# First gate projection from scaled rows with a second pass for the shift, and loads, stores and norms in another order

**Profile.** How to read it: one execution, slowest core, us unless ns; L and a number is a source line. 1 busy time by engine, 2 the same in 40 slices (tenths; PEclk the granted TensorE clock), 3 DMA queues, 4 the chain that set the end, 5 groups by cost and what they waited for, 6 DMA issues and landing times.

```text
span 881.1 us, 13191 instructions; the slowest of 8 cores (876.0 to 881.1 us)
## 1 busy us (share of the span) xinstructions
PE 791.4 (90%) x4028; PEld 371.5 (42%) x4028; DVE 517.7 (59%) x1030; ACT 311.9 (35%) x726; POOL 97.1 (11%) x153
## 2 busy tenths in 40 slices
PE   3489789899999997668979999999999999999997
PEld 1134444454455443324424444444444444444443
DVE  6585659878658744447757126784237842377422
ACT  3244474376546634337313301333003430044100
POOL 5135002300000141201203000000000000000000
PEclk9989899999999999779999999999999999999999
DMA  8999985786465699998499714113221132200021
GB/s 250 267 306 213 258 177 152 139 253 159 94 232 143 167 207 199 246 181 148 73 215 169 119 44 144 52 49 72 84 74 57 49 73 84 80 5 1 25 77 66
DMA packets 88469, 119.00 MB, mean 135 GB/s; under 512 B 48081, under 2 KB 48337, under 8 KB 88402
## 3 DMA queue, kind: packets, MB, share of 16 engines
q1 hardware_dynamic: 69248, 73.42, 31.5%
q0 software_dynamic: 18576, 44.57, 24.7%
q10 hardware_dynamic: 578, 0.18, 0.1%
HBM read 113.95 MB, written 16.78 MB: 148 GB/s over the span
## 4 chain that ended last, share of the span: by engine, by line
PE 61%; DMA 16%; DVE 9%; SPq 5%; issue 4%; ACT 3%; DVEq 0%; POOL 0%; ACTq 0%; POOLq 0%
PE pb L785 25%; PE pb L834 22%; PE pb L696 7%; DMA xres<-L_attn_X 6%; DMA x_scratch<-xres 4%; SPq L394 4%; DMA slot<-wmod_T 3%; PE pb L685 3%; DMA wvf<-L_attn_Wv 2%; PE pb L767 2%; DVE row L1178 1%; DMA wk<-Wk_by_head 1%; SPq L363 1%; DVE chain L1247 1%; ACT junk L938 1%
## 5 line engine op out<-in xcount | busy, mean ns | idle before, releaser
L834 PE MATMUL pb<-hT,w1q 128*128 128x512 bf16 x1024 | 225.3, 381 | 8.1 <-DVE xres L1276 6.3
L785 PE MATMUL pb<-w2q,act 128*128 128x512 bf16 x1024 | 221.7, 379 | 2.1 <-DVE t L1387 2.1
L1056 ACT ACTIVATE u<-pb,be_c 128x512 bf16<-128x512 f32 x128 | 87.8, 689 | 233.9 <-PE pb L834 228.7
L834 PEld LDWEIGHTS pb<-hT,w1q 128*128 128x128 bf16 x1024 | 100.0, 98 | 130.9 <-issue 13.2
L785 PEld LDWEIGHTS pb<-w2q,act 128*128 128x128 bf16 x1024 | 100.1, 98 | 123.1 <-issue 2.5
L1387 DVE SCALAR_TENSOR_TENSOR t<-u,ap_c,pb 128x512 f32<-128x512 bf16 x128 | 95.5, 746 | 36.1 <-ACT u L1056 35.1
L1412 DVE TENSOR_TENSOR t<-pb,gb 128x512 f32<-128x512 f32 x32 | 22.1, 692 | 148.9 <-PE pb L785 148.9
L767 PE MATMUL pb<-wo,gT 128*128 128x512 bf16 x256 | 64.3, 396 | 16.6 <-DVE xres L1276 15.2
L1391 DVE TENSOR_SCALAR act<-t,vecs_sb 128x512 bf16<-128x512 f32 x128 | 62.4, 487 | 14.4 <-DVE t L1387 0.9
L696 PE MATMUL pb<-hT,wq 128*128 128x512 bf16 x256 | 63.8, 394 | 5.7 <-DVE qring L1220 2.8
L696 PE MATMUL pb<-hT,wk 128*128 128x512 bf16 x256 | 62.3, 387 | 0.0
(11 more groups left out here) (133 smaller groups left out, 794.8 us busy)
## 6 DMA issues: line engine op xcount, KB each, us to landing
row<-wmod_T POOLq DMA_DIRECT2D x32, 512.0 KB, 7.7
slot<-wmod_T SPq DMA_DIRECT2D x16, 512.0 KB, 19.5
xres<-L_attn_X SPq DMA_DIRECT2D x32, 256.0 KB, 5.0
x_scratch<-xres SPq DMA_DIRECT2D x32, 256.0 KB, 5.3
slot<-x_scratch SPq DMA_DIRECT2D x16, 512.0 KB, 6.2
w1q<-L_ffn_W POOLq DMA_DIRECT2D x32, 256.0 KB, 13.3
w2q<-L_ffn_W POOLq DMA_DIRECT2D x32, 256.0 KB, 14.2
xres<-x_scratch SPq DMA_DIRECT2D x32, 256.0 KB, 3.1
```

The lines of the kernel that those rows point to most:

```text
L785: mm = tensor.matmul(p[:, :], act[:, fk, c * 128:(c + 1) * 128], w2[fk // 8][:, fk % 8, half * 512:(half + 1) * 512], start=(first and fk ...
L834: mm = tensor.matmul(p[:, :], w1[q][:, dk, f * 128:(f + 1) * 128], hT0[:, dk, :], start=(dk == 0), stop=(dk == 7))
L1056: scalar.activation(u_b[n % 2][:, :], bank(key)[:, :], AF.Sin, bias=be_c[:, fk:fk + 1], scale=0.1).then_inc(s_sin, 1)
```

**Old kernel.**

| | before |
|---|---|
| time, median of 3 | 885.18 us |
| profiled execution, its own time | 882.76 us |
| its span on the slowest core | 881.1 us |
| spans of the 8 cores | 876.0 to 881.1 us |
| mean granted TensorE clock of the cores | 0.969 to 0.977 |
| TensorE busy | 791.4 us (90%) |
| VectorE busy | 517.7 us (59%) |
| ScalarE busy | 311.9 us (35%) |
| GpSimd busy | 97.1 us (11%) |
| DMA | 119.00 MB, mean 135 GB/s |

**Computes.**

```python
mod = (silu(c) @ wmod).reshape(8, 6, 1, 1024)
sa, ca, ga, sb, cb, gb = mod[:, 0], ..., mod[:, 5]
ga = (2*(ga >= 0) - 1) * max(abs(ga), 0.25)          # gb likewise
h = layernorm(x) * (1 + ca) + sa
q, k, v = h @ Wq, h @ Wk, h @ Wv                     # 8 heads of 128
ret = (q @ k.T / sqrt(128) * decay) @ v              # per head, causal, decay gamma_h ** (n - m)
y = (ret - mean(ret)) * rsqrt(var(ret) + 1e-6)
x = x + ga * (silu(h @ W_G) * y @ W_O)
h = layernorm(x) * (1 + cb) + sb
z = h @ W1 + b1                                      # [2048, 4096]
imag = wi * sin(theta + 0.1*z)
x = x + gb * (relu(z + (cos(theta)*wr + sin(theta)*wi) * imag * 0.1) @ W2 + b2)
```

**Modification.** The modulation rows are streamed as eight ca rows and then eight sa rows, not in pairs. G of tile 0 is accumulated from rows that are only scaled (in `hT1`), and a second pass adds the shift by multiplying a spread sa column (`sa_b`) with the same weights; V of tile 0 uses rows that are scaled and shifted, as before. X and x2 row tiles are issued between the stores of residual tiles, not ahead of them. GpSimd issues the gb rows earlier, W1 block by block as V, G and the heads of tile 3 proceed, and W2 block by block as the first W1 pass proceeds. The norm of tile 1 is computed in pieces over more heads, k of tile 0 is copied earlier, `av` of tile 0 comes behind the k projection, and in the tails of tiles it comes one step later. In the last stage gated b2 is added to the loaded x2 tile before the W2 result is there.

```diff
...
-STREAM = []
-for _dk in range(8):
-    STREAM += [("ca", _dk), ("sa", _dk)]
+STREAM = [("ca", dk) for dk in range(8)] + [("sa", dk) for dk in range(8)]
 N_EARLY = len(STREAM)
...
     for k in range(8):
-        place[("gb", k)] = (2, 3, 0, 1, 0, 1, 8, 9)[k]
+        place[("gb", k)] = (2, 3, 0, 1)[k % 4]
     table, count = {}, [0] * 12
...
     return (first if j < 8 else second), (j % 8) // 4, j % 4
-HT_STEP = [[], [], [], [], [], [0, 1], [2, 3, 4], [5, 6, 7]]
+HT_STEP = [[], [], [], [], [], [], [0, 1, 2], [3, 4, 5, 6, 7]]
 MOD_STEP = [[], [], [0], [1], [2, 3], [4], [5, 6], [7]]
...
     junk = at("junk", A + 31744, [128, 4, 128], BF16)
+    sa_b = at("sa_b", A + 28672, [128, 8, 128], BF16)
     hT0 = at("hT0", 163840, [128, 8, 512], BF16)
...
         s_ca1 = sem("s_first_scale_column_ready")
+        s_hc = sem("s_h0_scaled")
+        s_sab = sem("s_first_shift_spread")
         s_wvf = [sem(f"s_wvf{k}_loaded") for k in range(8)]
...
                 transposed(2)
-                for c in range(4):
-                    issue(("x", 12 + c))
                 for g in range(8):
...
                     res_store(g)
+                    if g % 2 == 0:
+                        issue(("x", 12 + g // 2))
                 for n in (14, 15):
...
                 transposed(3)
-                for i in range(4):
-                    issue(("x2", i))
                 for g in range(8):
...
                     res_store(8 + g)
+                    if g % 2 == 0:
+                        issue(("x2", g // 2))
                 for n in (22, 23):
...
                 transposed(4)
-                for i in range(4, 8):
-                    issue(("x2", i))
                 for g in range(8):
...
                     res_store(16 + g)
+                    if g % 2 == 0:
+                        issue(("x2", 4 + g // 2))
                 for n in (30, 31):
...
                     gpsimd.dma_start(w2[q][:, f, :], W2_h[fk * 128:(fk + 1) * 128, :]).then_inc(s_w2[q], 16)
-                def w2_quarter(q):
-                    for f in range(8):
-                        w2_block(q, f)
                 gpsimd.memset(ones[:, :], 1.0).then_inc(s_ones, 1)
...
                     row_load("gb", k)
-                wait_full(gpsimd, ("vg", 3, 7))
+                for k in range(4, 8):
+                    summed("gb", k - 4)
+                    row_load("gb", k)
                 for dk in range(8):
+                    wait_full(gpsimd, ("vg", 3, 7 + dk))
                     w1_block(0, dk)
-                for k in range(4, 6):
-                    summed("gb", k - 2)
-                    row_load("gb", k)
-                wait_full(gpsimd, ("vg", 3, 15))
-                for dk in range(8):
-                    w1_block(1, dk)
-                hpre_free(4)
-                for k in range(6, 8):
-                    row_load("gb", k)
                 gpsimd.dma_start(gbb2[:, :], b2_h.to_broadcast([128, D])).then_inc(s_b2, 16)
...
                     wait_full(gpsimd, ("q", 24 + h))
+                    w1_block(1, h)
                     w1_block(2, h)
...
                     w1_block(3, h)
-                for f in range(4):
+                gpsimd.wait_ge(s_gated, 32)
+                for f in range(8):
+                    wait_full(gpsimd, ("w1", 0, f + 1))
+                    w2_block(0, f)
+                gpsimd.wait_ge(s_cons, ITEM[("x2", 7)] + 1)
+                for f in range(8):
+                    wait_full(gpsimd, ("w1", 0, f + 9))
                     w2_block(1, f)
-                gpsimd.wait_ge(s_cons, ITEM[("x2", 7)] + 1)
-                for f in range(4, 8):
-                    w2_block(1, f)
-                gpsimd.wait_ge(s_gated, 32)
-                w2_quarter(0)
                 wait_full(gpsimd, ("wo", 3, 7))
-                w2_quarter(2)
-                w2_quarter(3)
+                for q in (2, 3):
+                    for f in range(8):
+                        wait_full(gpsimd, ("w1", 0, 17 + (8 * (q - 2) + f) * 7 // 8))
+                        w2_block(q, f)
             @blk.tensor
...
                                 mm.then_inc(sem_full(("hT", 0, dk)), 1)
-                def first_vg(w):
-                    js = range(8) if w == "g" else range(8, 16)
+                def first_g():
+                    p = [take(("vg", 0, j)) for j in range(8)]
+                    for dk in range(8):
+                        tensor.wait_ge(s_hc, dk + 1)
+                        tensor.wait_ge(s_wg[dk], 16)
+                        for j in range(8):
+                            _, half, c = vg_kind(0, j)
+                            tensor.matmul(p[j][:, :], hT1[:, dk, c * 128:(c + 1) * 128],
+                                          wg[:, dk, half * 512:(half + 1) * 512], start=(dk == 0), stop=False)
+                    for dk in range(6):
+                        tensor.wait_ge(s_sab, dk + 1)
+                        for j in range(8):
+                            half = vg_kind(0, j)[1]
+                            tensor.matmul(p[j][:, :], sa_b[:, dk, :], wg[:, dk, half * 512:(half + 1) * 512],
+                                          start=False, stop=False)
+                    tensor.wait_ge(s_sab, 8)
+                    for j in range(8):
+                        half = vg_kind(0, j)[1]
+                        for dk in (6, 7):
+                            mm = tensor.matmul(p[j][:, :], sa_b[:, dk, :], wg[:, dk, half * 512:(half + 1) * 512],
+                                               start=False, stop=(dk == 7))
+                        mm.then_inc(sem_full(("vg", 0, j)), 1)
+                def first_v():
                     p = {}
                     for dk in range(8):
-                        if w == "g":
-                            tensor.wait_ge(s_h0, dk + 1)
-                            tensor.wait_ge(s_wg[dk], 16)
+                        tensor.wait_ge(s_h0, dk + 1)
+                        if dk < 3:
+                            tensor.wait_ge(s_wvl, dk + 1)
                         else:
-                            if dk < 3:
-                                tensor.wait_ge(s_wvl, dk + 1)
-                            else:
-                                tensor.wait_ge(s_wva, dk - 2)
-                            tensor.wait_ge(s_wvp, dk + 1)
-                        wt = wg if w == "g" else wv
-                        for j in js:
+                            tensor.wait_ge(s_wva, dk - 2)
+                        tensor.wait_ge(s_wvp, dk + 1)
+                        for j in range(8, 16):
                             _, half, c = vg_kind(0, j)
...
                             mm = tensor.matmul(p[j][:, :], hT0[:, dk, c * 128:(c + 1) * 128],
-                                               wt[:, dk, half * 512:(half + 1) * 512],
+                                               wv[:, dk, half * 512:(half + 1) * 512],
                                                start=(dk == 0), stop=(dk == 7))
...
                     if j == 0:
-                        av(n0 + 6)
                         skt(n0 + 7)
                     elif j == 1:
+                        av(n0 + 6)
                         kv(n0 + 7)
...
                 first_transposes()
-                first_vg("g")
-                first_vg("v")
+                first_g()
+                first_v()
                 for t in range(NT):
...
                         proj("q", wq, n)
-                        if s >= 2:
+                        if s >= 2 and t > 0:
                             av(n - 2)
...
                         proj("k", wk, n)
+                        if s >= 2 and t == 0:
+                            av(n - 2)
                         if s >= 1:
...
                                       bias=bi[:, dk:dk + 1], scale=sc[:, dk:dk + 1]).then_inc(s_h2, 1)
+                def first_scale(dk):
+                    scalar.wait_ge(s_ca1, dk + 1)
+                    wait_copied(scalar, ("hT", 0, dk))
+                    scalar.activation(hT1[:, dk, :], hT0[:, dk, :], AF.Copy, scale=ca_c[:, dk:dk + 1]
+                                      ).then_inc(s_hc, 1)
                 def first_modulate(dk):
-                    scalar.wait_ge(s_ca1, dk + 1)
                     scalar.wait_ge(s_cons, ITEM[("sa", dk)] + 1)
-                    wait_copied(scalar, ("hT", 0, dk))
+                    scalar.wait_ge(s_hc, dk + 1)
                     scalar.activation(hT0[:, dk, :], hT0[:, dk, :], AF.Identity,
...
                         ktm_copy(n0 + 7)
+                        if t >= 1:
+                            ln2_std(t - 1)
+                    elif j == 1:
                         squares(n0 + 6)
...
                             m4_cast(n0 + 6)
-                        if t >= 1:
-                            ln2_std(t - 1)
                     elif j == 3:
...
                 for dk in range(8):
-                    first_modulate(dk)
+                    first_scale(dk)
                     if dk == 2:
```

(73 more changed lines are left out.)

**Predicted.** The prediction took the kernel as bound by TensorE, losing time in gaps in the first 460 us. Terms 6 + 3 - 1 + 2 + 12 + 4 + 0.7 = 26.7 us, less a fifth, gave 21 us: 864 us, range 848 to 880.

**Outcome.** New time over old: 0.9877, so faster.

The changed kernel takes 874.69 us (median; 872.76 to 877.6), the kernel before 885.41 us beside it. The ratio is 0.9877, 95% interval 0.9837 to 0.9917: faster by 1.2%, 10.7 us. The forecast was 864 us, a gain of 21 us, with a range of 848 to 880 us.

What follows compares the result with a forecast made beforehand.

Steps and rivals of the forecast that it cites:

- The opening: Up to the first V, whose weights stand last in a load queue until 54.2 us: sum 0, within 3 us.
- The heads of the first tile: Norm in pieces, earlier k copy and later product with V cut short waits: 6 us, less 1 for crowded transposes.
- the tails between tiles: Between tiles, moving the product with V cuts its waits for the state cast: 3 us gained.
- the X loads that no longer stand ahead of the first store of tile 1: Near 170 us, where a store took 11.78 us behind four X loads: spreading the loads saves 2 us.
- half of the idle time of TensorE at 340 to 400 us: Residual round trips at 340 to 400 us: spreading the loads returns only half the idle time, 12 us.
- Taking W2 away from the last residual tiles: At 440 to 460 us: gives back 4 of the 6.3 us that TensorE is idle.
- The end: On the last output tile: one VectorE pass fewer, 0.7 us.
- The feared way to the other side: Three W1 blocks a head delay eight residual tiles 3 us each, eating all gains: 888 us; slower given 0.08.
- 26.7 us counted: Sum of all forecast terms over the kernel, before the deduction: 6 + 3 - 1 + 2 + 12 + 4 + 0.7.
- the fifth that was taken off: Deduction from the whole sum, since gaps closed in one place partly reopen in another: leaves 21 us.

**Why the forecast had the right direction and twice the gain.**

The main cause of the gain is the issue of the W2 blocks, which no longer come in bursts while the last eight residual tiles make their round trips to DRAM (a store, then the reload of the same small buffer). Residual tiles are the sums of the output projection with X; tiles 16 to 23 are added inside the heads of row tile 3, tiles 24 to 31 inside the first W1 pass. With the W2 bursts alone put back, the kernel took 890.41 us where the kernel before took 890.82; with the pacing of gb rows, W1 and W2 as the only change, the ratio to before is 0.9894, against 0.9877 for everything. The last eight residual tiles took 33 us before and 27 after (medians over the cores), 33 with all pacing undone, 34 with only that of W2 undone, and 28 with the pacing alone. All else of the change wins up to 5.4 us ahead of 320 us and loses it again by 397 us.

Point by point:

- The opening was forecast at 0, since V of the first tile waits for weights that stand last in a queue of loads. This held within its 3 us: the heads start at 72.4 us before and 72.2 after (medians over the cores), and at 72.6 to 74.4 in five other kernels with the new opening; the last load of V's weights lands at 66.5 us before and 65.9 after, and 64 more matmuls fitted into idle time. From 20 to 40 us the DMA share is 1.04 in both kernels, so splitting scale from shift changed the order in this stretch and not its end. The Trainium skill (DMA: Bandwidth & Descriptors, section "Issuing engines are not separate DMA queues") says that transfers issued by ScalarE, SyncE or GpSimd all run on the same 16 DMA engines and interleave. The traces agree: between 317 and 397 us a residual store of SyncE lands in 14.9 us beside 24 W1 blocks of GpSimd, and in 5.6 us beside 11.
- The heads of the first tile were forecast at 5 us net, the tails between tiles at 3, the X loads that no longer stand ahead of the first store of tile 1 at 2: 10 us. This was too much: the lead at the heads of tile 3 is 5.4 us, and 2.9 to 5.4 in the kernels that share the changed code up to there. The first tile gave 0.6 to 2.1 us of it and not 5. The waits for the state cast there (6.0 us before) gave way to new ones, for masks (3.6 us) and for copies of transposed rows (4.9 us); five of the transposes now stand in one step. From the start of the heads of tile 1 to that of tile 3 it took 165.9 us before and 161.8 after. With the row tiles put back ahead of the stores it took 162.4, so the spread loads hold about 0.6 us and not 2, and the changed order of steps in heads and tails some 3.5 us, about the 3 forecast.
- The step that failed is that half of the idle time of TensorE at 340 to 400 us, counted as 12 us, comes back when the loads are spread. (Half of the 20.7 us that the slowest core was idle there would have been 10.) It gave nothing: the median idle time of the cores there is 21.6 us before and 20.9 after. And the stage swallowed the lead. Over all that time the DMA engines are full (share 1.03 to 1.10 before, 1.05 to 1.18 after, from 320 us on), and between 300 and 400 us the traced cores moved 20.2 MB before and 19.9 MB after. Residual tile 23, which ends the heads of tile 3, comes at 397 or 398 us before, after, with the pacing undone and with the spread loads undone; it comes at 400 us with W2 in bursts and at 402 us with the pacing alone. What moved it far were the bytes: 384 us with 8 of the 32 W1 blocks loaded later, 372 us with 16 not loaded at all, 1.6 us a block in both. The forecast had said that transfers keep the engines near full there, and yet took half of the stall as a matter of order.
- One loss was not forecast at all: from residual tile 23 to tile 24 it takes 31.0 to 31.5 us in the kernels with the changed order of steps and 29.3 to 29.4 us in the two with the old one. On the slowest core a wait of 5.2 us for the state cast stands there after the change, and one of 2.5 us before; what makes it longer was not tested.
- Taking W2 away from the last residual tiles was forecast at 4 us. The mechanism was right, the size too small: their stretch is 6 to 7 us shorter, and W2 begins 7.5 us earlier. The forecast had read one stretch of 20 us, 440 to 460. There it was right (the median idle time fell from 4.3 to 0.3 us), but the waits go on to both sides of it.
- The end was forecast at 0.7 us for one VectorE pass; from W2's first matmul to the end it is 392.0 us before and 391.1 after.
- The feared way to the other side was that three W1 blocks a head instead of two keep the queue full and make each of the eight residual tiles in the heads of tile 3 wait 3 us more. The heads did become longer, 79.6 us up to tile 23 and not 76.0, but the third block did not make them end later: with two a head again tile 23 stands at 397 us too. Heads that started earlier ended at the same time.

So of 26.7 us counted, 10 were found only in part and then lost, 12 were not there, and 4 were about 7. That the result still lies in the range of 848 to 880 us is owed to the width of the range and to the fifth that was taken off, and not to the sum. What stays open: why W2 in bursts with W1 paced comes out slower (1.0011) than with all of it in bursts (0.9971), whose intervals just overlap.

**What to carry to other kernels.**

Where the DMA share stands near 1 over a whole stage, ask first when its last byte is through. In this kernel an earlier arrival at such a stage, or another order in it, was worth nothing, and only bytes taken out of it moved its end (1.6 us for each block of 256 KB written as bf16). Pacing bulk loads paid where the engines were not full all the time and small round trips on the critical path met a burst (DMA share 0.81, 0.44 and 1.02 in the three stretches of 20 us from 400 us on, before). A row of one stretch that has become better (6.53 to 14.94 us busy) is no gain until a milestone behind it comes earlier. And a milestone that comes later in a changed run is no price of the edit if the run was already late where the edit first acts: there the time between two milestones tells, here 162.4 against 161.8 us, and not the place of the second, 321.4 against 317.3 us.

**What the runs showed of the hardware.**

The same 256 KB store or reload takes 5 to 6 us from issue to landing (medians) beside 11 W1 blocks in 80 us, and 15 us beside 24 (one store 22.61 us); a transpose of 128 KB goes from 4.4 to 19.2 us, and SyncE was held 5.92 us in issuing one where 1.2 us is the median. The granted TensorE clock is lower where the engine stalls: 0.70 in the stretch from 360 to 380 us, where TensorE was busy 11.69 of 20 us, and 0.66 from 400 to 420 us with W2 in bursts (9.97 us busy), against 1.00 from 320 to 340 us before the change, where it is busy all the time. So part of each stall is paid again in slow matmuls: one group of eight took 3.43 us, at the 1.2 GHz level, and not 1.73, at 2.4 GHz.
